# Two feed-forwards of a long kernel: the order of VectorE's normalisation, gatings and residual sums

**Profiler page.** The page is one execution under the profiler, slowest core; times in us unless marked ns, Lnnn a source line. Parts: engine busy times, 40 slices in busy tenths (PEclk is TensorE's granted clock), DMA queues, the critical chain, the costliest instruction groups (busy, mean ns, idle before and its releaser), DMA issues. The chain is left out here.

```text
span 2285.4 us, 41658 instructions
## 1 busy us (share of the span) xinstructions
PE 1999.0 (87%) x14076; PEld 1258.4 (55%) x14076; DVE 1700.1 (74%) x4337; ACT 1304.6 (57%) x2668; POOL 978.6 (43%) x879
## 2 busy tenths in 40 slices
PE   6968988867999998859999968989988799899886
PEld 3313333336777776337777726656565566556544
DVE  3659999947888886648888756675676866866766
ACT  4954444435666665315444536685776466857765
POOL 0459999930000001524444414454353454544534
PEclk9979999978999999869999989999999899999999
DMA  1024232212121111451220021101100011011000
GB/s 65 14 66 146 75 137 85 74 74 77 47 65 38 38 38 71 120 168 43 57 57 27 12 79 35 36 2 36 29 8 29 10 36 36 2 36 36 2 1 37
DMA packets 44529, 116.70 MB, mean 51 GB/s; under 512 B 5416, under 2 KB 14400, under 8 KB 41856
## 3 DMA queue, kind: packets, MB, share of 16 engines
q1 hardware_dynamic: 44320, 114.06, 16.3%
HBM read 82.71 MB, written 16.12 MB: 43 GB/s over the span
## 5 line engine op out<-in xcount | busy, mean ns | idle before, releaser
L552 DVE TENSOR_TENSOR_SCAN ms_st<-ms_ring,ms_inp 128x1024 f32<-128x1024 f32 x128 | 286.1, 2278 | 3.3 <-ACT ms_ring L508 1.1
L593 PE MATMUL ms_p_y<-ms_st,k_consts 128*128 128x512 f32 x512 | 251.2, 614 | 33.3 <-DVE ms_st L552 32.8
L1753 ACT ACTIVATE at_sqq<-at_sqk,at_nb,at_rnq 128x128 f32<-128x128 f32 x512 | 245.8, 482 | 17.6 <-DVE at_nb L1860 15.1
L830 ACT ACTIVATE mo_hid<-mo_p_up,b_gw 128x512 f32<-128x512 f32 x256 | 169.6, 692 | 131.0 <-PE mo_p_up L94 130.2
L1819 DVE SCALAR_TENSOR_TENSOR at_oT<-at_bank,d_dv,d_tables 128x512 f32<-128x512 f32 x256 | 180.7, 747 | 82.4 <-ACT at_sqq L1713 43.3
L508 ACT ACTIVATE ms_ring<-a_delta 128x1024 f32<-128x1024 f32 x128 | 131.5, 1028 | 170.0 <-DVE ms_st L552 170.0
L1941 POOL TENSOR_TENSOR at_sqq<-at_sqq,at_rs 128x256 f32<-128x256 f32 x256 | 162.2, 648 | 153.4 <-DVE at_rs L1868 151.3
L1314 ACT ACTIVATE ba_pT<-ba_p_t 128x512 f32<-128x512 f32 x240 | 133.2, 596 | 162.1 <-PE ba_p_t L1198 160.2
L1165 POOL TENSOR_SCALAR_AFFINE_SELECT ba_pT<-ba_pT 128x512 f32<-128x512 f32 x224 | 138.5, 636 | 169.0 <-ACT ba_pT L1314 167.7
L593 PEld LDWEIGHTS ms_p_y<-ms_st,k_consts 128*128 128x128 f32 x512 | 88.3, 189 | 194.0 <-DVE ms_st L552 124.0
L87 DVE TENSOR_TENSOR mo_hid_lo<-mo_hid,mo_hid_hi 128x512 fp32r<-128x512 f32 x256 | 173.5, 692 | 15.1 <-ACT mo_hid_hi L834 9.7
(11 more groups left out here) (262 smaller groups left out, 5189.1 us busy)
## 6 DMA issues: line engine op xcount, KB each, us to landing
a_h<-B_scratch SPq DMA_DIRECT2D x32, 512.0 KB
ms_B_rest<-B_scratch SPq DMA_DIRECT2D x32, 512.0 KB, 4.0
mo_wb<-w_scratch SPq DMA_DIRECT2D x8, 2048.0 KB
at_v_mid<-at_v SPq DMA_DIRECT2D x24, 512.0 KB, 4.4
qk_scratch<-rq_hi SPq DMA_DIRECT2D x32, 256.0 KB, 4.4
c_kst<-qk_scratch SPq DMA_DIRECT2D x16, 416.0 KB
c_qx<-qk_scratch SPq DMA_DIRECT2D x64, 104.0 KB
bw_w_full<-in_W SPq DMA_DIRECT2D x2, 2048.0 KB
```

The costliest lines, as they stand in the source:

```text
L552: nc.vector.tensor_tensor_scan(st[:, at % NT, :], ring[at % ND][:, :], inp[:, at % NI, :], 0.0, ALU.mult, ALU.add).then_inc(st_done, 1)
L593: last = nc.tensor.matmul(p_y[:, c, a, :], ident, st[:, at % NT, a * TILE:(a + 1) * TILE], start=False, stop=n == NS - 1)
L830: nc.scalar.activation(hid[:, i, :], p_up[:, i, :], ACT.Gelu_apprx_tanh, bias=bias).then_inc(gelu_done, 1)
L1753: nc.scalar.activation(pr[:, H % RP, c, :], ms[:, H % 2, c, :], ACT.Exp, bias=nb[:, H % 2, c:c + 1], scale=rnq[:, i, 4 * hf + c:4 * hf + c ...
```

**Old kernel.**

| | us |
|---|---|
| median of three runs (2283.33 to 2288.45) | 2285.75 |
| profiled execution, its own time | 2287.19 |
| profiled execution, span | 2285.4 |
| first feed-forward: first hm to the end of the last residual sum | 1749.67 to 1823.52 |
| second feed-forward: the same | 2202.57 to 2278.79 |
| second, 2220.60 to 2240.00 (19.40 us, two tiles): TensorE, VectorE, ScalarE, GpSimd busy | 16.54, 16.06, 15.33, 10.21 |
| first, 1784.20 to 1802.60 (18.40 us, two tiles): the same four | 16.03, 17.89, 12.39, 10.25 |

**Reference program.**

```python
h = shift_token(x)                     # half of the channels come from the token before
mu = h.mean(-1, keepdims=True)
var = h.var(-1, keepdims=True)
h = (h - mu) / jnp.sqrt(var + 1e-05) * lg + lb
h = h @ w1 + b1                        # 128 -> 2 x 341
a, g = jnp.split(h, 2, axis=-1)
h = a * jax.nn.gelu(g, approximate=False)
x = x + h @ w2 + b2                    # 341 -> 128
...
x = x + gb * _L1_ffn_ref(h, ...)       # after the second layer only
```

**Modification.** The normalisation is cut in two, `affine` (xn and fh) and `halves` (fh_hi and fh_lo). It is made one tile ahead, where it was two, and its parts stand between the three gatings; the residual sum of tile `t - 1` comes after the third gating, as before, but with the next normalisation ahead of it. Both layers use this function.

```diff
--- before.py
+++ after.py
@@ -2117,7 +2117,7 @@
 
             @block.vector
             def _(dve):
-                def normalise(t):
+                def affine(t):
                     dve.wait_ge(rstd_done, t + 1)
                     if t >= 1:
                         dve.wait_ge(fh_done, t)
@@ -2127,6 +2127,8 @@
                         dve.wait_ge(flo_done, t)
                     nc.vector.tensor_scalar(fh[:, :], xn[:, :], W["ln"][:, 0:1], W["ln"][:, 1:2],
                                             ALU.mult, ALU.add).then_inc(fh_done, 1)
+
+                def halves(t):
                     dve.wait_ge(fh_done, t + 1)
                     if t >= 2:
                         dve.wait_ge(up_mm, 3 * t - 3)
@@ -2159,15 +2161,18 @@
                 dve.wait_ge(loaded, n_loads)
                 upper(nc.vector, w1[0][:, :], W["w1"][:, :]).then_inc(whi_done, 1)
                 upper(nc.vector, w2[0][:, :, :], W["w2"][:, :, :]).then_inc(whi_done, 1)
-                normalise(0)
-                normalise(1)
+                affine(0)
+                halves(0)
                 for t in range(NT):
-                    for r in range(3):
-                        gated(t, r)
+                    gated(t, 0)
+                    if t + 1 < NT:
+                        affine(t + 1)
+                    gated(t, 1)
+                    if t + 1 < NT:
+                        halves(t + 1)
+                    gated(t, 2)
                     if t > 0:
                         leave_down(t - 1)
-                    if t + 2 < NT:
-                        normalise(t + 2)
                     if 0 <= t - 2 < len(split):
                         if t == 2:
                             dve.wait_ge(parts_loaded, 16 * len(loads))
```

**Forecast.** The second feed-forward's lap was taken as bound by ScalarE's z waiting for VectorE's residual sum. 2285.75 + 11 (second feed-forward) + 2 (first feed-forward's end) = 2299 us, with 2293 to 2305 us in 8 of 10 cases.

**Effect.** The edit cost 0.94% of the run time.

The changed kernel is slower: 2306.24 us in the median (2305.73 to 2309.25, four runs), against 2286.43 us for the kernel before on the same chip. The ratio is 1.0094, with a 95% interval from 1.0081 to 1.0106. That is 20 us, where 13 were forecast.

A forecast was written before the change was run, and what follows sets the result against it.

The forecast's parts named there:

- Direction, and where in the lap: Second feed-forward: residual sum ends only 0.28 us before z; z to next hm takes 3.48 us; slower by over 0.2%: 0.90.
- The size of the delay: the failed step: Second feed-forward: residual sum ends about 8.0 us after the first hm; lap becomes 11.5 us, 1.8 more than before.
- The prediction's sum: Second feed-forward, end of residual sum after first hm: 5.92 + 2.67 for the moved normalisation - 0.32 = 8.3 us.
- the wait of 0.32 us that was counted: Second feed-forward: 0.32 us of the moved normalisation fills VectorE's wait for the third Gelu.
- the five middle laps: Second feed-forward, second to sixth tiles: each lap grows by 1.8 us.
- The last tiles of the second feed-forward: Second feed-forward: the seventh tile pays about 2 us in front of the last tile.
- The first feed-forward: First feed-forward, which has no z: nothing gained in the middle tiles, 2 us lost at the end.
- The named wait: First feed-forward: down product's one PSUM bank waits for the previous tile's residual sum, 0.34 us mid-stage, 2.06 before the last.

**Why the prediction was right in direction and too small.**

The main cause of the slowdown is that VectorE now makes the whole next normalisation ahead of the residual sum, while z on ScalarE, with the table load and the first Gelu of the next tile behind it, waits for that sum. In the second feed-forward, which has 15.9 of the 20.9 us that both grew by, the sum ended 8.53 us after a tile's first hm in place of 5.92, ScalarE waited 2.26 us for it, and the lap grew from 9.68 to 12.07 us. Two separate runs show it. With the sum put ahead of the second part of the normalisation (fh_hi and fh_lo) and of the third gating, the second feed-forward gave back 10.9 of its 15.9 us (2306.24 to 2296.01 us in all). With z alone made one tile later and the sum left late, it gave back 11.4 us (2296.63 us in all). The kernel before had medians of 2283.9 and 2286.43 us beside these kernels, so the gains of the stages are the surer ones.

- **Direction, and where in the lap.** The prediction said that the sum is not on VectorE's limit but stands just in front of z, and that z, table load and Gelu follow it in 3.5 us. That was right: from z's start to the next hm it was 3.49 us.
- **The size of the delay: the failed step.** The prediction's sum gave 8.3 us from the first hm to the end of the residual sum, and it lowered this to 8.0, "if the spread work collides less with GpSimd". It collided more: an operation of VectorE takes longer beside a pass of GpSimd, which is called blocking here. fh rose from 0.72 to 1.02 us and fh_lo from 0.69 to 1.64 us, since each now starts just after GpSimd has begun a pass of 1.3 us: the normalisation took 3.7 us in place of 2.67, 1.0 more. The casts of hm became shorter (0.43 in place of 0.96 us for the second), but gave back only 0.7 us beyond the wait of 0.32 us that was counted. The sum ended at 8.53 us, and the five middle laps lost 12.1 us, not 9. That 8.3 is near 8.53 is in part luck. With GpSimd's pass cut to 8 of 512 columns in both orders, the sum went from 5.83 to 7.12 us and the lap from 9.69 to 10.65: order alone delays the sum by 1.29 us, not by the 2.35 that the prediction's sum added, and the other 1.32 of the measured 2.61 us are added blocking, for which it had no term.
- **The last tiles of the second feed-forward.** Forecast were 2 us ahead of the last tile; measured were 2.6 there and 1.0 more behind its first hm. TensorE waited 2.92 us for fh_lo, its granted clock was 0.73 over that lap, and the matmuls from there into the last tile took 0.63 us each. The prediction had no term for a late fh_lo. How much of the 1.6 us it makes stays open: with the second up product put ahead of the waiting down product, the part behind the last tile's first hm fell from 12.50 to 10.58 us, though fh_lo was waited for as long.
- **The first feed-forward.** This is the second step that failed. The prediction said nothing gained in the middle and 2 us lost at the end, because the down product's single bank waits for the sum. Measured were 2.6 us lost over the first six laps, 2.5 us on the lap into the last tile, and nothing behind it: 5.0 us. The named wait is there (0.96 us per tile), but it was one of three bounds of nearly the same height. With the second up product put ahead of the waiting down product, the laps stayed at 9.0 to 9.5 us, as VectorE was full, and the stage fell only to 76.8 us, at its end. With the sum early, it stayed at 78.7 us, as TensorE waited up to 3.1 us for fh_lo. With both the sum and the normalisation early it fell to 75.3 us. It fell most, to 72.2 us, with GpSimd's pass cut short, that is with VectorE's blocking gone; the old order with the same cut took 68.7 us, so order alone costs 3.5 us here.
- **The range.** The two stages lost 20.9 us, where 13 were forecast. Of the 7.9 us between, 3.1 are the five middle laps of the second feed-forward, 3.0 the first feed-forward, and the rest mostly the last tiles of the second. The terms that were missing, more blocking and a late fh_lo, both add, and the time of 2306.24 us lies just above the range of 2293 to 2305.

How the 20 us divide between order and blocking: with GpSimd's long passes taken out of both kernels, the new order still cost 10.7 us (2289.90 against 2279.16), or 9.9 of the stages' 20.9. The other half appears only with the passes in place, and is an upper bound for blocking, as the cut also makes hm_lo 1.1 us sooner for the down products. The two are not separate causes, since blocked time counts in the second stage because it stands ahead of the sum. The best order that was tried, the whole normalisation behind the first gating and the sum behind the second, still took 2291.25 us against 2284.42 before. That spreading doesn't pay is shown for these orders only; a spread normalisation that is still made two tiles ahead was not run.

**What to carry to other kernels.**

Work put into an engine's idle time isn't free when that idle time stands behind its last product for another engine: before reordering, find for each result who waits for it and with how much slack (here 0.28 us), and keep the one with the least slack first. When work is moved between an engine's operations, look at what the neighbour that shares its ports does at the new place; here a subtraction of 0.69 us became one of 1.64 us, and the casts that it freed had stood ahead of a wait, where shorter ones brought the old order's sum only 0.09 us forward. A result made one stage ahead in place of two must be checked against the time at which its consumer needs it, and not only against the consumer's last use; here TensorE came to wait up to 2.92 us for fh_lo.

**What the hardware showed that was not expected.**

- A blocked VectorE operation shows as a longer one, not as idle time. One cast of 0.43 us took 1.98 us with two GpSimd passes back to back beside it (with both the sum and the normalisation early), and VectorE's busy share hides this. The Trainium skill (SBUF — State Buffer, section "Who interferes with whom") says that the later of the two fully blocks until the first has finished. The trace agrees nearly: fh and fh_lo ended 0.29 and 0.55 us after GpSimd's pass, somewhat less than the 0.55 and 0.69 us that they take unblocked. It was always VectorE that paid most, while some of GpSimd's passes grew from 1.29 to 1.38 us.
- TensorE's clock fell to the lower of its two levels (1.2 of 2.4 GHz) behind single waits of 2.79 and 2.92 us, ahead of which matmuls had run at the upper one, and each matmul of 512 columns then took 0.63 us in place of 0.40. The first was in the kernel with the residual sum early, the second in the changed kernel. The granted clock was 0.58 over the 3.7 us behind the first wait and 0.73 over the lap that holds the second. The kernel before shows it too, in its last tiles (behind waits of 2.06 and 2.93 us for the residual sum), so the change moved it and didn't bring it in. That a late input costs more than its wait in this way is seen in these rows; how much of the kernel's time it makes was not measured apart.
